# Two-way scan: one GpSimd multiplication for both states of a pair

## The chip, the cores and the metric

The kernel runs on one core of a Trainium2 chip. The metric is the time of one execution on the device in microseconds (us): the median of several executions. A profile is one further reading of one execution, with a start and a duration for every instruction. Its engines are called PE (TensorE, the matrix multiplier; PEld is its weight load), DVE (VectorE), ACT (ScalarE), POOL (GpSimd) and SP (SyncE, which here only issues DMAs). Its time is a span, from the first instruction to the last.

## The reference

The network has four layers on an input of 4 x 128 x 64 x 64: a sparse attention, a scan, a rank-one attention and a two-way scan. Only the last one concerns us. It flattens the input to a sequence of 16384 positions with 128 channels, widens them to 256 and runs a state-space recurrence with 16 states for each channel, once forwards and once backwards:

```python
dA = jnp.exp(jnp.einsum('bld,dn->bldn', delta, A))
dBu = jnp.einsum('bld,bln,bld->bldn', delta, Bm, u)
def step(h, inp):
    dA_l, dBu_l, C_l = inp
    h = dA_l * h + dBu_l
    y = jnp.einsum('bdn,bn->bd', h, C_l)
    return (h, y)
...
y = y + u * D
y = y * jax.nn.silu(z)
```

Here `delta` is a softplus of a projection of `u`, and `u` is a convolved and activated projection of the input. The sum of the two directions is normalised in groups, activated and added to the input. What the change touches is the product of `h` with its row of `C`, state by state, whose sum over the 16 states is `y`.

## The kernel before

`two_way_scan_layer` (from line 1312) cuts the sequence into 16 chunks of 1024 positions (`CH`) and goes over them 16 times forwards and 16 times backwards, so the chunk number `K` runs to 32 (`NK`). Each chunk has two tiles of 128 channels (`TI`), `e` 0 and 1. A chunk with one channel tile is a stage `S`; there are 64 (`NS`). A stage has 16 states, worked as 8 pairs (`PAIRS`); `r` is the pair's number in its stage, `P` its number in all, and a unit is one state of one stage. Every tile of a unit is 128 x 1024 in float32.

For each unit DVE runs one scan (`scan`, line 1965, profile line L1979) that takes a decay from ACT and an input from PSUM and writes the state into one of 4 slots of `h` (`HS`). POOL multiplies that slot by the unit's C row (`product`, line 1898, L1901), and PE adds the product up in PSUM (`add_pair`, line 1570, L1583). The C row comes by DMA from DRAM, spread over all partitions (`load_c`, line 1426, L1432), into one of 8 slots of `hc` (`CS`); POOL writes its product into that same slot. `h`, `decay` and `hc` are parts of one buffer, which the profile calls `l_ring`.

The engines follow lists written out by hand, and semaphores tie them together. What matters around the change:

- DVE, for each pair: the two scans, `even_input` of the next pair (line 1958, L1963), two copies of one column (`keep`, L1987). Behind pair 1 it also turns the stage before into `y` (`add_y`, L1947), and behind pair 3 it works on the next stage's `delta` (`soft_max`, L1939). Backwards, stages with `e` 1 have two `result` steps (L1954, L1956). A scan waits for `hc_done` to have reached `unit - HS + 1`, which is that the product of the unit four earlier, the last to use its slot of `h`, is done.
- POOL, for each pair: the product of the first unit, which waits for its C row and for its scan, then the same for the second. Behind pair 1 (`e` 1) it has `split_rest` (L1866), behind pair 2 `gating` of the stage before (L1896) and `soft_low` (L1875), behind pair 3 `soft_sum` (L1880), behind pair 4 `input_rate` (L1886), behind pair 5 (`e` 1) `split_last` (L1870). The last three but one prepare `delta` and `du` for the next stage.
- PE, for each pair P: `turn_back(P)` (L1566), the stage's pieces for that pair, the first half of `add_pair(P - 2)`, `broadcast_B(P + 1)` (line 1549, L1556), which fills the PSUM that `even_input(P + 1)` waits for, and the second half of `add_pair(P - 2)`. The pieces of pair 6 are `turn_du` (line 1535, L1539): eight transposes of the next stage's `du`, which wait for `input_rate`.
- SP issues the C rows in order; `load_c` of a unit waits until PE has added up the unit eight earlier. After the twelfth row of a stage (`q` 11) it issues `cross_delta` of the next stage (line 1435, L1439), which waits for `soft_sum`, and the rows of units 12 to 15 stand behind it.

Of the kernel before, what the change touches and what calls it, by code (L numbers as in the profile page):

```python
# [12 lines left out]
ALU = mybir.AluOpType  # L13
# [1298 lines left out]
def two_way_scan_layer(nc, x_dram, w, w3, conv3, sel, weights_in, retired, out):  # L1312
# [12 lines left out]
    HS, DS, CS, XS = 4, 4, 8, 4  # L1325
    ctx = ExitStack()
    with ctx:
# [12 lines left out]
        h, decay, hc = slots(0, HS), slots(HS, DS), slots(HS + DS, CS)  # L1340
# [38 lines left out]
        c_in = [sem(f"c_in_{i}") for i in range(CS)]  # L1379
        first_half_mm = sem("first_half_mm")  # L1380
        crossed_in = [sem(f"crossed_in_{i}") for i in range(2)]
        hc_done = sem("hc_done"); sum_mm = sem("sum_mm"); y_out = sem("y_out"); gated_ready = sem("gated_ready")
# [19 lines left out]
        with nc.Block() as block:  # L1402

            @block.gpsimd
            def _(pool):
                pool.sem_clear(retired)

        with nc.Block() as block:
# [452 lines left out]
            @block.gpsimd  # L1861
            def _(pool):
                def split_rest(K):
                    pool.wait_ge(part_ready, 2 * K + 1)
                    own = rest[0:PARTS * SEL, :]
                    nc.gpsimd.tensor_tensor(own, own, part[:], ALU.subtract).then_inc(rest_ready, 1)  # L1866

                def split_last(K):
                    pool.wait_ge(part_ready, 2 * K + 2)
                    nc.gpsimd.tensor_tensor(stack[:, K % 2, :], rest[0:PARTS * SEL, :], part[:],  # L1870
                                            ALU.subtract).then_inc(stack_ready, 1)

                def soft_low(T):
                    pool.wait_ge(exp_ln, 3 * T + 2)
                    nc.gpsimd.tensor_tensor(z3[:], z1[:], z3[:], ALU.subtract).then_inc(low_ready, 1)  # L1875

                def soft_sum(T):
                    pool.wait_ge(max_ready, T + 1)
                    pool.wait_ge(low_ready, T + 1)
                    nc.gpsimd.tensor_tensor(delta[:, T % 2, :], delta[:, T % 2, :], z3[:], ALU.add).then_inc(delta_ready, 1)  # L1880

                def input_rate(T):
                    K, e = divmod(T, TI)
                    pool.wait_ge(delta_ready, T + 1)
                    pool.wait_ge(u_out, 4 * K + 2 * e + 2)
                    nc.gpsimd.tensor_tensor(du[:, T % 2, :], delta[:, T % 2, :], u[:, K % 2, e, :],  # L1886
                                            ALU.mult).then_inc(du_ready, 1)

                def gating(S):
                    K, e = divmod(S, TI)  # L1890
                    pool.wait_ge(y_out, S + 1)
                    if forward(K):
                        pool.wait_ge(gate_out, 2 * S + 2)
                    else:
                        pool.wait_ge(gate_loaded, 16 * (S - NCH * TI) + 16)
                    nc.gpsimd.tensor_tensor(yg[:, S % 3, :], yg[:, S % 3, :], gate[:, e, :], ALU.mult).then_inc(gated_ready, 1)  # L1896

                def product(unit):
                    pool.wait_ge(c_in[unit % CS], 16 * (unit // CS) + 16)
                    pool.wait_ge(scan_done, unit + 1)  # L1900
                    nc.gpsimd.tensor_tensor(hc[:, unit % CS, :], h[:, unit % HS, :], hc[:, unit % CS, :],  # L1901
                                            ALU.mult).then_inc(hc_done, 1)

                split_rest(0)
                split_last(0)
                soft_low(0)
                soft_sum(0)
                input_rate(0)
                for P in range(NS * PAIRS):
                    S, r = divmod(P, PAIRS)  # L1910
                    product(2 * P)
                    product(2 * P + 1)
                    if r == 2 and S:
                        gating(S - 1)
                    if S % TI == 1 and S // TI + 1 < NK:
                        if r == 1:
                            split_rest(S // TI + 1)
                        if r == 5:
                            split_last(S // TI + 1)
                    if S + 1 < NS:  # L1920
                        if r == 2:
                            soft_low(S + 1)
                        if r == 3:
                            soft_sum(S + 1)
                        if r == 4:
                            input_rate(S + 1)
                gating(NS - 1)
# [323 lines left out]
```

## Time and profile before

| | us |
|---|---|
| median of 3 runs | 10350.09 |
| lowest and highest run | 10337.53, 10355.27 |
| span of the profiled execution | 10336.1 |
| PE busy in the span | 9223.6 |
| DVE busy | 8280.1 |
| ACT busy | 8167.7 |
| POOL busy | 6021.7 |

The profiled execution's own time on the device isn't given apart from its span; the three runs lie 1.4 to 19.2 us above that span. The busy times are sums over four layers that have different limits, so they don't tell what bounds the two-way scan. For that one reads its stretch alone: who waits for whom in it, and then one stage of it in order of time.

### The profile page before, as it was taken

Reading aid. Unit: us, or ns where it says so; the run is one execution under the profiler, and the core shown is the slowest. Engines: PE = TensorE matmul, PEld = TensorE weight load, DVE = VectorE, ACT = ScalarE, POOL = GpSimd, SP = SyncE. Lnnn points to the kernel's source line nnn. Section 1 sums busy time; section 2 is a strip of 40 time slices with the busy share of each in tenths; the row PEclk is TensorE's granted clock in tenths of the full one; section 3 lists DMA queues with packets and bytes.
Section 4 is the critical chain, followed back from the end, with each engine's and each line's share of the span. In section 5 each row is a group of like instructions: output and inputs, shape, how many; then the busy total and the mean of one; then the engine's idle time right before and its main releaser. Section 6 shows DMA issues by size and latency. Waiting matters only on the chain. (4 is left out here: it accounts for less than half of the span.)

```text
span 10336.1 us, 147095 instructions
## 1 busy us (share of the span) xinstructions
PE 9223.6 (89%) x50532; PEld 4656.2 (45%) x50532; DVE 8280.1 (80%) x7254; ACT 8167.7 (79%) x15277; POOL 6021.7 (58%) x3396
## 2 busy tenths in 40 slices
PE   9999999999888888888888899989999998888885
PEld 6767767777533333333333344433333333333332
DVE  7858858668499999999999811129999999999997
ACT  5646646556499999999999755559999999999995
POOL 0000000000099899899899600019999999999996
PEclk9999999999899999999999999999999999999997
DMA  0000000000055555555555400015656565656666
GB/s 39 0 1 0 0 1 0 0 0 0 16 175 182 185 180 180 184 182 180 185 179 181 132 8 8 8 51 187 199 195 201 193 198 193 199 194 199 195 200 226
DMA packets 338555, 1249.82 MB, mean 121 GB/s; under 512 B 39280, under 2 KB 39408, under 8 KB 334448
## 3 DMA queue, kind: packets, MB, share of 16 engines
q1 hardware_dynamic: 338032, 1243.13, 36.6%
q8 instruction: 294, 4.82, 0.2%
q14 instruction: 229, 1.88, 0.1%
HBM read 1144.40 MB, written 56.62 MB: 116 GB/s over the span
## 5 line engine op out<-in xcount | busy, mean ns | idle before, releaser
L1901 POOL TENSOR_TENSOR l_ring<-l_ring 128x1024 f32<-128x1024 f32 x1024 | 2453.6, 2426 | 154.6 <-DVE l_ring L1979 153.5
L996 POOL TENSOR_TENSOR l_hc<-l_h,l_hc 128x1024 f32<-128x1024 f32 x1024 | 2419.0, 2369 | 94.1 <-DVE l_h L1095 89.2
L1979 DVE TENSOR_TENSOR_SCAN l_ring<-l_ring,l_carry,l_ps 128x1024 f32<-128x1024 f32 x960 | 2199.3, 2332 | 1.0
L1095 DVE TENSOR_TENSOR_SCAN l_h<-l_decay,l_carry,l_ps 128x1024 f32<-128x1024 f32 x768 | 1754.6, 2331 | 18.6 <-ACT l_decay L866 7.0
L116 POOL COPY l_qm<-l_q 128x128 f32 x128 | 82.1, 643 | 2576.4 <-PE l_ps L188 2180.9
L882 ACT ACTIVATE l_xt<-l_duT,l_BT 128x128 f32<-128x128 f32 x4736 | 1441.2, 388 | 13.3 <-PE l_ps L698 13.2
L1791 ACT ACTIVATE l_xt<-l_duT,l_BT 128x128 f32<-128x128 f32 x4096 | 1247.1, 390 | 0.0
L1583 PE MATMUL l_ps<-l_ring,w_sb 64*64 64x512 f32 x8192 | 1187.1, 652 | 0.8 <-PE l_ps L1583 0.4
L715 PE MATMUL l_ps<-l_hc,w_sb 64*64 64x512 f32 x8192 | 1155.6, 635 | 2.3 <-POOL l_hc L996 1.8
L212 PE MATMUL l_ps<-l_attnT,l_vT 128*128 128x128 f32 x8192 | 1096.2, 277 | 1.3 <-ACT l_attnT L283 1.3
L212 PEld LDWEIGHTS l_ps<-l_attnT,l_vT 128*128 128x128 f32 x8192 | 1014.6, 192 | 138.0 <-issue 114.7
L188 PE MATMUL l_ps<-l_k,l_qm 128*128 128x512 f32 x2048 | 1053.8, 599 | 17.9 <-DVE l_E L395 17.9
L698 PE MATMUL l_ps<-w_sb,l_xt 128*128 128x128 f32 x4736 | 674.0, 286 | 272.9 <-DVE l_h L1095 222.4
L698 PEld LDWEIGHTS l_ps<-w_sb,l_xt 128*128 128x128 f32 x4736 | 525.1, 144 | 804.0 <-DVE l_h L1095 714.1
L1222 PE MATMUL l_ps<-l_E,l_hs 128*128 128x512 f32 x2048 | 880.0, 592 | 5.2 <-DVE l_hs L1288 5.2
L401 DVE SCALAR_TENSOR_TENSOR l_E<-l_relu,l_E 128x1024 f32<-128x1024 f32 x512 | 626.5, 1224 | 287.4 <-ACT l_E L276 287.4
L276 ACT ACTIVATE l_E<-l_E,l_offsets 128x1024 f32<-128x1024 f32 x512 | 587.0, 1147 | 290.6 <-DVE l_E L395 290.5
L270 ACT ACTIVATE l_relu<-l_ps,l_offsets 128x1024 f32<-128x1024 f32 x512 | 570.8, 1115 | 273.3 <-PE l_ps L188 271.6
L1249 ACT ACTIVATE l_E<-l_g,l_neg_max,l_f 128x4096 f32<-128x4096 f32 x128 | 486.4, 3800 | 379.8 <-PE l_ps L1222 367.9
L1566 PEld LDWEIGHTS l_ps<-w_sb,l_xt 128*128 128x128 f32 x4096 | 452.7, 144 | 583.4 <-DVE l_ring L1979 489.4
L1963 DVE TENSOR_TENSOR l_ps<-l_du,l_ps 128x1024 f32<-128x1024 f32 x512 | 620.3, 1211 | 116.4 <-PE l_ps L1556 115.1
L395 DVE TENSOR_TENSOR l_E<-l_relu,l_ps 128x1024 f32<-128x1024 f32 x512 | 624.0, 1219 | 87.1 <-ACT l_relu L270 86.9
(239 smaller groups left out, 15004.1 us busy)
## 6 DMA issues: line engine op xcount, KB each, us to landing
l_hc<-l_rows_dram SPq DMA_DIRECT2D x1024, 512.0 KB, 4.7
l_ring<-l_rows_dram SPq DMA_DIRECT2D x1024, 512.0 KB, 5.1
l_crossed<-l_delta SPq DMA_DIRECT2D x160, 256.0 KB, 3.8
l_gate_dram<-l_gate SPq DMA_DIRECT2D x32, 512.0 KB, 6.6
l_recon_dram<-l_recon SPq DMA_DIRECT2D x32, 512.0 KB, 6.6
l_gate<-l_gate_dram SPq DMA_DIRECT2D x32, 512.0 KB, 5.5
l_xw<-x_dram SPq DMA_DIRECT2D x30, 513.5 KB, 6.7
x_dram<-x SPq DMA_DIRECT2D x16, 512.0 KB, 2.6
```

The lines of the kernel that those rows point to most:

```text
L188: ins = nc.tensor.matmul(logits[c % 2][:, j * BANK:(j + 1) * BANK], qm[:, h, :], k[:, c * CH + j * BANK:c * CH + (j + 1) * BANK], start=Tr ...
L212: ins = nc.tensor.matmul(ps[:, bank, 0:128], vT[:, t * 128:(t + 1) * 128], attnT[:, g % 2, j * 128:(j + 1) * 128], start=t == 0, stop=t == ...
L698: ins = nc.tensor.transpose(state_bank(odd, hf)[:, t * 128:(t + 1) * 128], xt[:, (n + hf) % XS, t * 128:(t + 1) * 128], ident)
L715: ins = nc.tensor.matmul(ps[to, 4 + j, :], ident[own, own], hc[own, (2 * P + odd) % CS, half(j)], start=k == 0 and phase == 0, stop=k == P ...
L882: ins = nc.scalar.activation(into, own if odd else own[:, ::-1, :], ACT.Identity, scale=BT[:, p, blk, at:at + 1])
L996: nc.gpsimd.tensor_tensor(hc[:, unit % CS, :], h[:, unit % HS, :], hc[:, unit % CS, :], ALU.mult).then_inc(hc_done, 1)
L1095: nc.vector.tensor_tensor_scan(h[:, unit % HS, :], decay[:, unit % DS, :], odd_in if odd else even_in, before, ALU.mult, ALU.add).then_inc ...
L1222: ins = nc.tensor.matmul(ps[:, j, :], hs[:, s, :], E[:, s, j * BANK:(j + 1) * BANK], start=start, stop=stop)
L1583: ins = nc.tensor.matmul(ps[to, 4 + j, :], ident[own, own], hc[own, (2 * P + odd) % CS, half(j)], start=r == 0 and phase == 0, stop=r == P ...
L1791: ins = nc.scalar.activation(xt[:, (2 * P + hf) % XS, t * 128:(t + 1) * 128], duT[:, S % 2, 4 * hf + t, :], ACT.Identity, scale=BT[:, K % ...
L1901: nc.gpsimd.tensor_tensor(hc[:, unit % CS, :], h[:, unit % HS, :], hc[:, unit % CS, :], ALU.mult).then_inc(hc_done, 1)
L1979: nc.vector.tensor_tensor_scan(h[:, unit % HS, order], decay[:, unit % DS, order], x_now[:, order], before, ALU.mult, ALU.add).then_inc(sc ...
```

## The change

`product` takes a pair in place of a unit. It waits for both C rows and for the second scan of the pair, and multiplies two neighbouring slots of `h` by two neighbouring slots of `hc` in one instruction of 128 x 2048. At its end it raises `hc_done` by 2. The loop calls it once for each pair. Nothing else is touched; the pieces behind each pair stay where they are.

```diff
-                def product(unit):
-                    pool.wait_ge(c_in[unit % CS], 16 * (unit // CS) + 16)
-                    pool.wait_ge(scan_done, unit + 1)
-                    nc.gpsimd.tensor_tensor(hc[:, unit % CS, :], h[:, unit % HS, :], hc[:, unit % CS, :],
-                                            ALU.mult).then_inc(hc_done, 1)
+                def product(P):
+                    unit = 2 * P
+                    for i in range(2):
+                        pool.wait_ge(c_in[(unit + i) % CS], 16 * (unit // CS) + 16)
+                    pool.wait_ge(scan_done, unit + 2)
+                    own, c_rows = slice(unit % HS, unit % HS + 2), hc[:, unit % CS:unit % CS + 2, :]
+                    nc.gpsimd.tensor_tensor(c_rows, h[:, own, :], c_rows, ALU.mult).then_inc(hc_done, 2)
...
                 for P in range(NS * PAIRS):
                     S, r = divmod(P, PAIRS)
-                    product(2 * P)
-                    product(2 * P + 1)
+                    product(P)
                     if r == 2 and S:
                         gating(S - 1)
```

## Rows read from the trace of the kernel before

**Rows 1.** The page's first line.

```profile
span 10336.1 us, 147095 instructions
```

**Rows 2.** Stretches: us; busy PE, PEld, DVE, ACT, POOL; PE clock; DMA. Forward half.

```profile
7500.00:8000.00 500.00, 455.88 (x2475) 174.17 (x2468) 477.49 (x419) 493.12 (x974) 483.73 (x205) 0.97 0.59 195
...
7957.75:7959.67 1.92, 1.92 (x9) 0.31 (x9) 0.93 (x1) 1.92 (x5) 1.92 (x2) 0.50 1.01 416
```

**Rows 3.** Who waited for whom in the two-way scan: total us, times, longest.

```profile
PE l_ps L1539 <- POOL l_du L1886: 151.0, 61, 5.6
POOL l_ring L1901 <- DVE l_ring L1979: 149.3, 110, 6.8
...
DVE l_ps L1963 <- PE l_ps L1556: 115.1, 74, 7.9
```

**Rows 4.** The scans by line: duration in ns (min/median/max), first and last start.

```profile
L1979 DVE TENSOR_TENSOR_SCAN l_ring<-l_ring,l_carry,l_ps x960: 2311/2328/2349, 7045.1 to 10245.6; 128x1024 f32<-128x1024 f32 x192
```

**Rows 5.** DVE in order of time, one forward stage, pairs 2 to 7: start, us.

```profile
7929.81 4.57 DVE L1979 TENSOR_TENSOR_SCAN l_ring<-l_ring,l_carry,l_ps 128x1024 f32<-128x1024 f32 x2
...
7941.28 1.42 DVE L1939 SCALAR_TENSOR_TENSOR l_delta<-l_delta,l_z 128x1024 f32<-128x1024 f32 x1
...
7948.36 4.58 DVE L1979 TENSOR_TENSOR_SCAN l_ring<-l_ring,l_carry,l_ps 128x1024 f32<-128x1024 f32 x2
...
7954.10 4.58 DVE L1979 TENSOR_TENSOR_SCAN l_ring<-l_ring,l_carry,l_ps 128x1024 f32<-128x1024 f32 x2
7960.75 1.23 DVE L1963 TENSOR_TENSOR l_ps<-l_du,l_ps 128x1024 f32<-128x1024 f32 x1 [2.06 <-PE l_ps L1556]
...
7962.01 4.59 DVE L1979 TENSOR_TENSOR_SCAN l_ring<-l_ring,l_carry,l_ps 128x1024 f32<-128x1024 f32 x2
```

**Rows 6.** POOL in the same stage, in order of time.

```profile
7932.29 4.69 POOL L1901 TENSOR_TENSOR l_ring<-l_ring 128x1024 f32<-128x1024 f32 x2 [1.37 <-DVE l_ring L1979]
7936.93 2.36 POOL L1896 TENSOR_TENSOR l_yg<-l_yg,l_gate 128x1024 f32<-128x1024 f32 x1
...
7941.57 5.67 POOL L1901 TENSOR_TENSOR l_ring<-l_ring 128x1024 f32<-128x1024 f32 x2
...
7949.50 4.70 POOL L1901 TENSOR_TENSOR l_ring<-l_ring 128x1024 f32<-128x1024 f32 x2
...
7956.45 4.67 POOL L1901 TENSOR_TENSOR l_ring<-l_ring 128x1024 f32<-128x1024 f32 x2
7961.08 2.14 POOL L1870 TENSOR_TENSOR l_stack<-l_rest,l_part 96x1024 bf16<-96x1024 f32 x1
```

**Rows 7.** PE in the same stage, around the transposes of `du`.

```profile
7953.23 1.09 PE L1566 MATMUL l_ps<-w_sb,l_xt 128*128 128x128 f32 x8
7956.64 1.18 PE L1539 MATMUL l_ps<-w_sb,l_du 128*128 128x128 f32 x8 [2.32 <-POOL l_du L1886]
7957.75 1.99 PE L1583 MATMUL l_ps<-l_ring,w_sb 64*64 64x512 f32 x8
7959.67 1.04 PE L1556 MATMUL l_ps<-l_stack,sel 96*128 96x512 bf16 x2
```

**Rows 8.** POOL's groups by line: count, busy us, mean ns, idle before.

```profile
L994 POOL COPY l_carry<-l_h 128x1 f32<-128x1 f32 x768 | 146.2, 190 | 195.2 <-DVE l_h L1095 195.0
...
L956 POOL TENSOR_TENSOR l_usq<-l_u 128x1024 f32<-128x1024 f32 x16 | 30.4, 1902 | 125.0 <-ACT l_u L787 125.0
```

**Rows 9.** PE at two transposes of `du` in the backward half.

```profile
9147.79 1.06 PE L1539 MATMUL l_ps<-w_sb,l_du 128*128 128x128 f32 x8 [1.33 <-POOL l_du L1886]
...
9356.84 1.88 PE L1539 MATMUL l_ps<-w_sb,l_du 128*128 128x128 f32 x8 [2.57 <-POOL l_du L1886]
```

**Rows 10.** SP in the stage of rows 5, and the rows' landing times.

```profile
7952.41 15.58 SPq L1432 DMA_DIRECT2D l_ring<-l_rows_dram  x7
...
DMA to landing us min/median/max: 3.4/5.1/10.8
```

**Rows 11.** The last pair of the layer on POOL.

```profile
10245.81 4.69 POOL L1901 TENSOR_TENSOR l_ring<-l_ring 128x1024 f32<-128x1024 f32 x2 [1.07 <-DVE l_ring L1979]
```

## The prediction

> **What bounds the kernel now.** The change lies in the last layer, whose scans run from about 6939 us to 10248 us of a span of 10336.1 us [rows 1, 4]: 64 stages of some 51.7 us. First I read the busy times of one forward stretch [rows 2]. In 500 us ACT is busy for 493, POOL for 484, DVE for 477, PE for 456. Four engines are nearly full, so no busy share names the bound; the waits have to. Then the list of waits over the layer [rows 3]. Its line to look at is PE before the transposes of `du` (L1539), which waits 151.0 us in 61 cases for POOL's `input_rate` (L1886): 2.5 us in nearly every one of the 63 stages that prepare a next one. DVE in turn waits 115.1 us before `even_input` (L1963) for PE's broadcast (L1556). POOL waits 149.3 us for scans.
>
> One stage in order of time shows that these are one chain [rows 5 to 7]. POOL is idle for 1.37 us until the first scan of pair 2 ends, multiplies from 7932.29, and then has not a gap until `input_rate` is done at about 7956.45: the pairs 2, 3 and 4, and `gating`, `soft_low`, `soft_sum` and `input_rate` between them. PE, idle for 2.32 us, starts the transposes at 7956.64; behind them on its list stand a half of `add_pair` and the broadcast (7959.67); DVE, idle for 2.06 us, takes `even_input` at 7960.75, 4.30 us after POOL was done. From there DVE runs at its own pace to pair 2 of the next stage, where POOL has caught up and waits again. So a stage lasts for DVE's own stretch plus a stretch of POOL that starts at a scan of pair 2. Whatever lengthens POOL between that scan and `input_rate` lengthens every stage.
>
> **The change part by part.** *The later start.* The product of pair 2 now waits for the second scan. The pair's two scans start at 7929.81 and end at 7934.38 [rows 5]; one takes 2.33 us [rows 4], so the first ended at 7932.14 and POOL started 0.15 us behind it. It will start at 7934.53: 2.24 us later. Behind it on POOL stand `gating`, `soft_low` and everything to `input_rate`, and all of it moves. No DMA is issued by the moved step, and it passes no other queue.
>
> *One instruction for two.* From the start of pair 2 to the next piece POOL takes 4.64 us (7932.29 to 7936.93), from pair 5 to its next piece 4.63 [rows 6]. What merging saves isn't in the trace, since no POOL instruction there has 2048 columns. The nearest row to a fixed cost is a copy of a single column, 0.19 us [rows 8]; two products of 2.37 us that follow each other show 4.69 us [rows 6], so 0.05 us of it is hidden already. I take 0.14 us saved for each pair. The ends are 0.19 us (the whole column copy) and -0.05 us (the overlap is lost and nothing else won); nothing excludes the loss. A farther end is the one two-input product that ran faster, a tile times itself at 1.90 us [rows 8]; it is a rival below.
>
> The Trainium skill (GPSIMD Engine Reference, section Elementwise — side-by-side cycle accounting) measures a two-input addition of 2048 columns at 4497 ns on this engine. Against the 4.69 us of the row that would be an estimated saving of 0.19 us for each pair, and by it the sum below would be 107 us instead of 117. No run here shows such an instruction yet.
>
> *The walk through one stage*, with 0.14 us saved in each pair [rows 6]:
> - pair 2 starts at 7934.53, `gating` at 7934.53 + 4.50 = 7939.03;
> - `gating` and `soft_low` take 4.64 us (7936.93 to 7941.57): pair 3 starts at 7943.67;
> - pair 3 and `soft_sum` take 7.93 us (7941.57 to 7949.50), less 0.14: pair 4 at 7951.46. These 7.93 hold a stretch of 0.98 us (5.67 against 4.69 for two products), which lies beside DVE's `soft_max` at 7941.28 [rows 5]. After the change `soft_low` lies there; I let the stretch stand, since that too is a POOL operation with two inputs;
> - pair 4 and `input_rate` take 6.95 us, less 0.14: done at 7958.27, against 7956.45. The chain is 1.82 us later, which is 2.24 - 3 x 0.14.
>
> *The slots of `h`.* The scans of pair 5 now need the whole product of pair 3: it ends at 7943.67 + 5.67 - 0.14 = 7949.20, and those scans started at 7948.36 [rows 5], so they wait for about 0.9 us. The scans of pair 6 need pair 4, done at 7956.02, and start at about 7956.1 instead of 7954.10, 2.0 us late. This isn't paid on top: DVE would be through with pair 6 at 7960.7, and PE's broadcast comes at 7959.67 + 1.82, so `even_input` starts at 7962.57 all the same. Of that shift DVE waits 2.0 us before scans, where it waited for nothing, and still some 2 us before `even_input`. The scans of the next pair 0 need pair 6: pair 5 from 7958.27, `split_last` at 7962.77, pair 6 from 7964.9 to 7969.4. Those scans come a pair later than pair 7 (7962.01 + 1.82 + 5.75 = 7969.6), so 0.2 us of cover is left; with nothing saved in a pair the cover is gone and costs 0.2 us.
>
> *Its end.* By the next pair 2 POOL has more time than before, since the stage is longer, and waits for the scan again. So the shift is paid once in each stage, and 61 of 63 show that they wait on this chain [rows 3]: 63 x 1.82 = 114.7 us. The last pair of the layer started at 10245.81 behind its first scan [rows 11]; it starts 2.24 us later and saves 0.14, and everything after it is a chain: 2.1 us. Sum: 117 us.
>
> *TensorE's clock.* PE's idle time before the transposes grows from 2.32 us to some 3.3, as `turn_back` before it moves only by 0.9 with the scans of pair 5 [rows 7]. The granted clock is 0.97 over the long stretch, and 0.50, the lower of its two levels (1.2 against 2.4 GHz), in the 1.92 us behind the transposes, where the sums take 1.99 us and the broadcast 1.04 [rows 2, 7]. The eight transposes themselves take 1.06, 1.18 and 1.88 us in rows where PE had waited 1.33, 2.32 and 2.57 us [rows 7, 9], so both levels occur there. Transposes all at the lower level add 0.70 us to a stage, 44 us in 63; all of it at the upper level gives back 0.1 us of the transposes and half of the sums and the broadcast, 1.6 us together, or 50 us if the forward half had it. I take 0, as I have rows for either.
>
> Against the profiled execution's span of 10336.1 us the sum gives 10453 us. The median of the runs stands 14 us above that span, which I take to be launch, end and spread; the prediction for it is 10350 + 117 = 10467 us, 1.1% more.
>
> *The second C row.* A pair waits for two rows. Those of units 12 and 13 stand on SP behind `cross_delta`, which waits for `soft_sum`; the one for unit 13 goes out at 7952.41 and lands 5.1 us later, 10.8 at most [rows 10]. With `soft_sum` 2.24 - 0.28 = 1.96 us later it lands at 7959.5, at most 7965.2; pair 6 starts at 7964.9, or 7962.8 in stages without `split_last`. So the usual landing is hidden, and the slowest one costs POOL up to 2.4 us in stages where pair 6 has 2.3 us to spare before the next scans: nothing.
>
> **The rivals.**
> - *The long instruction is much cheaper.* The chain breaks even where merging saves 2.24 / 3 = 0.75 us in each pair. At the pace of the 1.90 us row it would save 4.64 - 3.80 = 0.84 us; each stage would then win 0.28 us, 63 of them 18 us, less 2: some 10334 us, not slower. For it: POOL's time for 1024 columns isn't one number in the trace. Against it: that row reads one tile twice, and every product with two tiles takes about 2.35 us. Chance 0.05.
> - *ACT is the bound of the forward half* and the wait of PE there is slack. ACT is idle for 7 us of 500 [rows 2]. Then only the 32 backward stages pay: 58 + 2 us, 10410 us. Against it: DVE's wait at 7960.75 was ended by PE, and PE's by POOL [rows 5, 7]. Chance 0.06.
> - *The new waits before scans stop ACT.* ACT fills a slot of `decay` when the scan four units earlier is through. With DVE held up for 2.0 us in pairs 5 and 6, ACT is held up as well, and in the forward half it has little to spare: 0.7 us of a stage of 51 [rows 2], and the 1.82 us by which the stage grows. If nothing of its idle time lies where those waits fall, it comes up to 2.0 us late to the next pairs, in 32 stages: 64 us more, 10531 us. It decides from the point where ACT's waits in a stage pass 2.5 us. Against it: ACT runs ahead of DVE, and the wait moves both alike. Chance 0.06.
> - The forecast, with its bounds, has the remaining 0.83.
>
> **How the numbers follow.** With the savings' ends the sum is 63 x (2.24 - 0.57) + 2 = 107 us to 63 x (2.24 + 0.15 + 0.2) + 2 = 165 us; the clock's ends add or take some 45 to 50. They will hardly all fall on one side: I take 65 to 180 us, 10415 to 10530 us, for the forecast's own range and for the range at all, since the rivals beyond it hold less than 0.2. About 0.2% (21 us) is what a measurement of this kernel can tell from no change. The first rival lies within it or below; so faster 0.03, same 0.05, slower 0.92.
>
> **What would show it.** Right: POOL starts each L1901 at least 0.15 us behind a second scan; one L1901 takes about 4.55 us; DVE's scans (L1979) wait for POOL, some 2 us in each stage and 120 us in all, where they waited for nothing; its wait before L1963 stays near 115 us; PE waits some 3.3 us before L1539, 200 us in all; the stage is near 53.5 us. Wrong: a product of pairs at 3.9 us or less; waits of L1901 for a DMA; L1539 no longer released by POOL; or ACT without idle time in the forward half.

## The result, and the profile after

| | before | after |
|---|---|---|
| median, us | 10348.85 | 10493.2 |
| ratio to before (95% interval) | | 1.0141 (1.0129 to 1.0153) |
| span of the profiled execution, us | 10336.1 | 10487.8 |

The change costs 144 us. The forecast was 117, slower, and the time lies in its range. The page's first line and its rows for the merged product and for the scans (line, operation, count; busy us, mean ns; idle before, and who ended it):

```profile
span 10487.8 us, 146583 instructions
...
L1904 POOL TENSOR_TENSOR l_ring<-l_ring 128x2048 f32<-128x2048 f32 x512 | 2324.9, 4546 | 374.3 <-DVE l_ring L1980 355.9
...
L1980 DVE TENSOR_TENSOR_SCAN l_ring<-l_ring,l_carry,l_ps 128x1024 f32<-128x1024 f32 x960 | 2199.6, 2333 | 112.0 <-POOL l_ring L1904 111.3
```

The same two groups in the kernel before:

```profile
L1901 POOL TENSOR_TENSOR l_ring<-l_ring 128x1024 f32<-128x1024 f32 x1024 | 2453.6, 2426 | 154.6 <-DVE l_ring L1979 153.5
...
L1979 DVE TENSOR_TENSOR_SCAN l_ring<-l_ring,l_carry,l_ps 128x1024 f32<-128x1024 f32 x960 | 2199.3, 2332 | 1.0
```

POOL works 129 us less than before and waits 220 us more. The scans, which had waited for next to nothing (1.0 us), now wait 111 us for POOL. The list of waits of the whole layer, to be laid beside [rows 3]:

```profile
POOL l_ring L1904 <- DVE l_ring L1980: 351.1, 217, 9.8
...
PE l_ps L1539 <- POOL l_du L1886: 215.8, 64, 4.5
DVE l_ps L1964 <- PE l_ps L1556: 153.6, 73, 7.9
...
DVE l_ring L1980 <- POOL l_ring L1904: 117.7, 110, 1.2
```

One forward stage of the same kind as in [rows 5 to 7], first POOL from pair 2 to pair 5 in order of time (start, us):

```profile
7874.05 4.55 POOL L1904 TENSOR_TENSOR l_ring<-l_ring 128x2048 f32<-128x2048 f32 x1 [1.53 <-DVE l_ring L1980]
7878.55 2.39 POOL L1896 TENSOR_TENSOR l_yg<-l_yg,l_gate 128x1024 f32<-128x1024 f32 x1
7880.88 3.35 POOL L1875 TENSOR_TENSOR l_z<-l_z 128x1024 f32<-128x1024 f32 x1
7884.20 4.52 POOL L1904 TENSOR_TENSOR l_ring<-l_ring 128x2048 f32<-128x2048 f32 x1
...
7891.00 4.54 POOL L1904 TENSOR_TENSOR l_ring<-l_ring 128x2048 f32<-128x2048 f32 x1
...
7897.80 4.54 POOL L1904 TENSOR_TENSOR l_ring<-l_ring 128x2048 f32<-128x2048 f32 x1
```

Then DVE in that stage, pair 2, `soft_max`, and the three places where it waits:

```profile
7869.30 4.58 DVE L1980 TENSOR_TENSOR_SCAN l_ring<-l_ring,l_carry,l_ps 128x1024 f32<-128x1024 f32 x2
...
7880.78 1.24 DVE L1940 SCALAR_TENSOR_TENSOR l_delta<-l_delta,l_z 128x1024 f32<-128x1024 f32 x1
...
7888.86 4.58 DVE L1980 TENSOR_TENSOR_SCAN l_ring<-l_ring,l_carry,l_ps 128x1024 f32<-128x1024 f32 x2 [1.11 <-POOL l_ring L1904]
...
7895.67 4.59 DVE L1980 TENSOR_TENSOR_SCAN l_ring<-l_ring,l_carry,l_ps 128x1024 f32<-128x1024 f32 x2 [0.99 <-POOL l_ring L1904]
7902.85 1.23 DVE L1964 TENSOR_TENSOR l_ps<-l_du,l_ps 128x1024 f32<-128x1024 f32 x1 [2.59 <-PE l_ps L1556]
```

And PE at the transposes of `du`:

```profile
7893.50 1.09 PE L1566 MATMUL l_ps<-w_sb,l_xt 128*128 128x128 f32 x8 [0.61 <-DVE l_ring L1980]
7897.99 1.94 PE L1539 MATMUL l_ps<-w_sb,l_du 128*128 128x128 f32 x8 [3.40 <-POOL l_du L1886]
7899.86 1.98 PE L1583 MATMUL l_ps<-l_ring,w_sb 64*64 64x512 f32 x8
7901.78 1.04 PE L1556 MATMUL l_ps<-l_stack,sel 96*128 96x512 bf16 x2
```

The end of pair 2's second scan is 7873.88. POOL starts 0.17 us behind it, and `input_rate` is done, by the next start, at 7897.80, which is 23.92 us behind; in the stage of the kernel before it was 7956.45 - 7934.38 = 22.07 [rows 5, 6]. PE then needs 7902.85 - 7897.80 = 5.05 us until `even_input` can start, against 4.30. Read from every inner stage in the same way, as a mean over 60 of them (the stages 2 to 61; ends taken from start and duration):

| us, mean of a stage | before | after | difference |
|---|---|---|---|
| end of pair 2's second scan to end of `input_rate` (POOL) | 22.17 | 24.05 | +1.88 |
| from there to `even_input` of pair 7 (PE) | 4.11 | 4.67 | +0.56 |
| from there to the end of pair 2's second scan in the next stage (DVE) | 25.47 | 25.41 | -0.06 |
| the stage | 51.75 | 54.13 | +2.38 |

Below, the first three rows are called POOL's part, PE's part and DVE's stretch. 63 x 2.38 us is 150 us, and the two spans differ by 151.7. So the loss has two parts: POOL's later chain, 118 us, and PE's part of it, 35 us. In the second part PE does the same work, but more slowly: of its 0.56 us the transposes take 0.33 (1.38 to 1.71 in the mean), the sums behind them 0.24 and the broadcast 0.09, and the waits between them are 0.10 shorter. The granted clock of a stretch of 6 us in the stage shown is 0.51, the third figure from the end of this line:

```profile
7897.00:7903.00 6.00, 5.01 (x22) 2.27 (x26) 3.41 (x3) 5.61 (x14) 6.00 (x3) 0.51 0.85 343
```

The lower clock was there before as well, but later: in [rows 7] the transposes still ran in 1.18 us and only the work behind them was slow. Transposes above 1.5 us occur in 20 of the 60 stages before and in 43 of them after.

### The profile page after: what moved, and what is told of

Read it like the earlier page. It is cut to its first block and busy times, and to the rows that moved or that the text cites. A ratio compares the mean times of both kernels' runs of the same rounds, so it can differ in the third digit from the quotient of the medians.

```text
span 10487.8 us, 146583 instructions
## 1 busy us (share of the span) xinstructions
PE 9264.6 (88%) x50532; PEld 4667.6 (45%) x50532; DVE 8276.6 (79%) x7254; ACT 8189.8 (78%) x15277; POOL 5955.6 (57%) x2884
## 5 line engine op out<-in xcount | busy, mean ns | idle before, releaser
L1904 POOL TENSOR_TENSOR l_ring<-l_ring 128x2048 f32<-128x2048 f32 x512 | 2324.9, 4546 | 374.3 <-DVE l_ring L1980 355.9
L698 PE MATMUL l_ps<-w_sb,l_xt 128*128 128x128 f32 x4736 | 674.2, 286 | 273.3 <-DVE l_h L1095 222.3
L1566 PE MATMUL l_ps<-w_sb,l_xt 128*128 128x128 f32 x4096 | 569.4, 283 | 146.4 <-DVE l_ring L1980 143.4
```

The costliest lines, as they stand in the source:

```text
L698: ins = nc.tensor.transpose(state_bank(odd, hf)[:, t * 128:(t + 1) * 128], xt[:, (n + hf) % XS, t * 128:(t + 1) * 128], ident)
L1566: ins = nc.tensor.transpose(odd_bank(hf)[:, t * 128:(t + 1) * 128], xt[:, (2 * P + hf) % XS, t * 128:(t + 1) * 128], ident)
L1904: nc.gpsimd.tensor_tensor(c_rows, h[:, own, :], c_rows, ALU.mult).then_inc(hc_done, 2)
```

## The experiments

The theory is the one of the prediction: a stage is DVE's own stretch plus the chain from pair 2's scan through POOL to `input_rate` and through PE to `even_input`; the second scan's wait makes the chain longer. Its rivals were that the merged instruction itself costs, by freeing two slots of `h` only at its end, and for PE's part, that it isn't the clock. All times are medians, beside runs of the kernel before on the same chip (10342 to 10345 us).

### The later start alone, without merging

```diff
-                    pool.wait_ge(scan_done, unit + 1)
+                    pool.wait_ge(scan_done, unit - unit % 2 + 2)
```

> The kernel before with two products for each pair, but both wait for the pair's second scan: the later start alone, without the merging. Theory (the chain from pair 2's scan to input_rate sets the stage): POOL starts 2.25 us later and nothing is saved, so 2.25 us, and about 0.55 us of slower TensorE clock behind a longer idle time, in each of 63 stages, 2 us at the end: 178 us, some 10527 us (10505 to 10545), slower than the changed kernel. Rival (what costs is that a pair's two slots of h come free together, at the end of one long instruction): here they come free one by one, so 10350 to 10380 us.

Measured: 10517.2 us, ratio 1.0167 (1.015 to 1.0184), 24 us above the changed kernel. The stage's POOL part is 24.37 us, 2.20 more than before, and PE's 4.73. The list of waits:

```profile
PE l_ps L1539 <- POOL l_du L1886: 300.7, 64, 4.9
DVE l_ps L1963 <- PE l_ps L1556: 282.7, 66, 7.9
```

With two instructions, slots that come free singly and only the start changed, the loss is all there, and larger. So the loss is the later start, and the merging as such earns: (24.37 - 24.05) x 63 = 20 us, close to the difference of the two medians.

### Six slots of h

```diff
-    HS, DS, CS, XS = 4, 4, 8, 4
+    HS, DS, CS, XS = 6, 4, 8, 4
```

> The changed kernel with 6 slots of h in place of 4, so that no scan has to wait for the product two pairs earlier. Theory: DVE's 111 us of waits before scans vanish, but the chain through input_rate is the same and DVE waits that much longer before even_input (from 154 us to some 260): 10493 us, give or take 15. Rival (those 111 us are the loss): some 10380 us.

Measured: 10489.7 us, ratio 1.0141 (1.0124 to 1.0158): the same as the changed kernel. DVE's groups:

```profile
L1980 DVE TENSOR_TENSOR_SCAN l_ring<-l_ring,l_carry,l_ps 128x1024 f32<-128x1024 f32 x960 | 2199.1, 2332 | 0.9
L1964 DVE TENSOR_TENSOR l_ps<-l_du,l_ps 128x1024 f32<-128x1024 f32 x512 | 620.1, 1211 | 284.5 <-PE l_ps L1556 283.5
```

The 111 us before scans are gone and stand before `even_input` instead. The most visible new wait of the changed kernel costs nothing; it only shows where DVE spends a delay that comes by another way.

### Pair 2 alone as two products

```diff
-                    product(P)
+                    if r == 2:
+                        single(2 * P)
+                        single(2 * P + 1)
+                    else:
+                        product(P)
```

Here `single` is the old product of one unit, behind its own scan.

> The changed kernel, but the product of pair 2 of each stage is again two instructions, the first behind the first scan; the other seven pairs stay merged. Theory: the chain starts as before and saves 0.14 us in pairs 3 and 4, so each stage is 0.28 us shorter than before: some 10333 us (10320 to 10350), and DVE's 111 us of waits for POOL before scans are gone. Rival (the merged release of h costs in every pair): seven eighths of the loss stay, some 10475 us.

Measured: 10457.5 us, ratio 1.0109 (1.0092 to 1.0126). This missed. In the stages without `split_rest` all is as expected: POOL's part is 21.9 us, and the median stage is 51.2 us forwards and 50.3 backwards. In the others pair 1, merged, ends later, `split_rest` behind it too, and pair 2's first product starts 1.1 us late. That doesn't explain their medians of 54.7 and 58.9 us. What does is `soft_max`. One such stage, POOL and then DVE:

```profile
7969.64 2.38 POOL L1875 TENSOR_TENSOR l_z<-l_z 128x1024 f32<-128x1024 f32 x1
7971.97 4.53 POOL L1904 TENSOR_TENSOR l_ring<-l_ring 128x2048 f32<-128x2048 f32 x1
7977.66 2.34 POOL L1880 TENSOR_TENSOR l_delta<-l_delta,l_z 128x1024 f32<-128x1024 f32 x1 [1.16 <-DVE l_delta L1950]
```

```profile
7970.66 6.92 DVE L1950 SCALAR_TENSOR_TENSOR l_delta<-l_delta,l_z 128x1024 f32<-128x1024 f32 x1
```

An operation of 1.2 us has lasted 6.92, until 1.1 us behind the end of the POOL instruction that ran. Here the second theory was formed: `soft_max`, which has both inputs in SBUF, gets no turn while a POOL instruction runs, so a longer one holds it up longer, and `soft_sum` behind it on POOL as well.

### Pairs 0 to 2 as two products

Against the kernel of the last section:

```diff
-                    if r == 2:
+                    if r < 3:
```

> The changed kernel with pairs 0, 1 and 2 of each stage as two products again, so that split_rest behind pair 1 ends in time for pair 2's first product; pairs 3 to 7 are merged. With pair 2 alone as two products this holds in the stages without split_rest (21.87 us from pair 2's second scan to the end of input_rate), and in the others pair 2 starts 1.1 us late and DVE's soft_max then takes 6.9 us in place of 1.4. Theory: all stages are now like the first sort, 0.28 us shorter than before, some 10331 us (10315 to 10350). Rival (what merges pairs 3 to 7 costs in the stages with split_rest for another reason): stays at 10440 us or above.

Measured: 10339.4 us, ratio 0.9996 (0.9987 to 1.0006). POOL's part is 22.00 us, and `soft_max` is short again in all but 6 of the 64 stages (min/median/max in ns):

```profile
L1950 DVE SCALAR_TENSOR_TENSOR l_delta<-l_delta,l_z x64: 1416/1444/5519, 6929.0 to 10183.1; 128x1024 f32<-128x1024 f32 x64
```

So the five pairs behind pair 2 can be merged at no loss, where pair 2 starts in time behind its first scan. There is no gain in it either: POOL's part is 0.17 us shorter than before, and the stage isn't (51.85 us against 51.75).

### gating behind pair 6, in the kernel before and in the changed one

```diff
-                    if r == 2 and S:
-                        gating(S - 1)
...
+                    if r == 6 and S:
+                        gating(S - 1)
```

> The changed kernel with gating moved in the same way, behind pair 6. Theory: from pair 2's second scan to the end of input_rate 24.05 - 2.33 = 21.7 us, less than the 22.17 of the kernel before; PE's idle time before the transposes falls with it. Some 10330 us (10300 to 10360): the whole loss is back, although every pair is still one instruction behind its second scan. Rival (the merged release or the second wait of each pair costs by itself): 10440 to 10490 us.

> The kernel before (two products for each pair) with gating moved from behind pair 2 to behind pair 6, out of the stretch of POOL between pair 2's scan and input_rate. Theory (that stretch sets the stage): it gets 2.3 us shorter, DVE's waits before even_input at pair 7 (1.8 us in a stage) and PE's before the transposes go. Forward stages then meet ACT, which is busy for 50.6 of their 51.3 us, so 0.6 us each there and 1.7 us in the backward ones: about 75 us less than before, some 10270 us (10230 to 10300). Rival (the stage is bound by POOL's whole work, whatever its order): no gain, 10345 us.

Measured: with merged pairs 10342.8 us, ratio 1.0001 (0.9991 to 1.001). Taking 2.3 us out of the chain gives the whole 144 us back, with every pair still merged and behind its second scan. POOL's part is 21.74 us, PE's 4.08, and PE's wait before the transposes is near that of [rows 3]:

```profile
PE l_ps L1539 <- POOL l_du L1886: 135.0, 63, 2.3
```

The time is that of the kernel before although POOL's part is 0.43 us shorter than there. DVE's own stretch takes that back: it is 25.94 us in place of 25.47, mostly because the scans now wait for POOL's products, 27 us in all.

In the kernel before the same move gave 10329.4 us, ratio 0.9986 (0.9976 to 0.9996), where 10270 was expected: a miss. In half of its stages POOL's part is 19.8 us, as meant; in the others POOL comes late to pair 2, by 0.4 to 1.3 us, and `soft_max` meets a running product:

```profile
L1939 DVE SCALAR_TENSOR_TENSOR l_delta<-l_delta,l_z x64: 1215/1458/4836, 6925.1 to 10159.2; 128x1024 f32<-128x1024 f32 x64
```

24 of 59 inner stages have a `soft_max` above 2 us, with a mean of 3.8. Backwards they are the 14 stages with two `result` steps and one more, and there the loss is plain: those 14 take 55.4 us in place of 53.2, the other 16 take 49.5 in place of 51.4, so those stages lose what the others gain. POOL's part isn't what is lost, since it is 20.4 us there, still below the 22.2 before. PE hardly waits for POOL before the transposes any more, 5.4 us in all within the layer where it was 145.4, and it waits longer for scans before the broadcast (96.8 us in the kernel before):

```profile
PE l_ps L1556 <- DVE l_ring L1979: 163.5, 116, 6.0
```

So with the chain shortened by this much, it no longer sets these stages: DVE's own work does, and what `soft_max` takes longer is paid there. Forwards a stage gained 0.3 us (51.2 to 50.9), close to the expected 50.6 of ACT's work.

### Where soft_max falls: pair 3 as two products or as one

Both have `gating` behind pair 6 and pairs 0 to 2 as two products; they differ in pair 3.

```diff
-                    if r < 3:
+                    if r < 4:
```

> gating behind pair 6, pairs 0 to 3 as two products each, pairs 4 to 7 merged. Theory: the short stretch of POOL of the kernel with gating late (19.8 us from pair 2's second scan to the end of input_rate, 0.14 less for the merged pair 4), without its bad stages: there POOL came late to pair 2 (in half of the stages, by 0.3 to 1.0 us), no POOL instruction ended within 0.6 us of soft_max's start, and soft_max took 3.8 us in place of 1.4. The merged pairs 4 to 7 take 0.6 us of work off POOL in a stage, so POOL is in time, and the two single products of pair 3 put a POOL boundary 0.3 us behind soft_max's start. Forward stages meet ACT (50.6 us of work), backward ones DVE (50.5): some 10275 us (10250 to 10310), faster than both kernels. Rival (it makes no difference where soft_max falls): 10330 us, as with gating late alone.

> The same, but pair 3 merged as well. Theory: pair 3's one instruction now runs from 4.9 to 9.4 us behind pair 2's second scan, over soft_max's start at 6.9, and no POOL instruction ends within 0.6 us of it; so soft_max takes 3.5 us or more in every stage, soft_sum behind it on POOL waits, and 2 us or more of the gain are lost in each: 10330 us or more, at least 50 us above the kernel with pair 3 as two products. Rival (soft_max's length has another cause): as that kernel, less 0.14 us in each stage.

Measured: pair 3 as two products 10299.3 us, ratio 0.9954 (0.9941 to 0.9968), faster than both kernels; pair 3 merged 10461.9 us, ratio 1.0112 (1.0097 to 1.0127). One stage of the first, POOL and DVE:

```profile
7926.35 2.36 POOL L1875 TENSOR_TENSOR l_z<-l_z 128x1024 f32<-128x1024 f32 x1
7928.68 5.67 POOL L1909 TENSOR_TENSOR l_ring<-l_ring 128x1024 f32<-128x1024 f32 x2
...
7930.69 1.43 DVE L1950 SCALAR_TENSOR_TENSOR l_delta<-l_delta,l_z 128x1024 f32<-128x1024 f32 x1
```

And of the second:

```profile
7972.19 4.54 POOL L1904 TENSOR_TENSOR l_ring<-l_ring 128x2048 f32<-128x2048 f32 x1 [1.00 <-DVE l_ring L1990]
7977.90 2.35 POOL L1880 TENSOR_TENSOR l_delta<-l_delta,l_z 128x1024 f32<-128x1024 f32 x1 [1.17 <-DVE l_delta L1950]
...
7973.18 4.64 DVE L1950 SCALAR_TENSOR_TENSOR l_delta<-l_delta,l_z 128x1024 f32<-128x1024 f32 x1
```

Where pair 3 is two products, the first of them ends about 0.3 us after `soft_max`'s start, DVE gets its turn there, and the second product is the one that waits (5.67 us for two). Where it is one, DVE stands until 7976.7 and is done at 7977.82. Over all stages (min/median/max in ns; first with two products, then with one):

```profile
L1950 DVE SCALAR_TENSOR_TENSOR l_delta<-l_delta,l_z x64: 1214/1440/4471, 6928.3 to 10133.1; 128x1024 f32<-128x1024 f32 x64
```

```profile
L1950 DVE SCALAR_TENSOR_TENSOR l_delta<-l_delta,l_z x64: 2446/4631/4764, 6929.0 to 10294.1; 128x1024 f32<-128x1024 f32 x64
```

With two products 17 of the 64 are still above 2 us, 3.3 us in the mean, which may be why the time is 10299 and not the 10275 expected; with one all 64 are. One instruction in place of two, 163 us: merging can cost a third party that has nothing to do with the pair. In the changed kernel itself this doesn't happen, since `gating` ends 0.1 us behind `soft_max`'s start (7880.88 against 7880.78) and `soft_low` takes the wait.

### PE kept busy ahead of the transposes

Extra matmuls, into PSUM that the transposes then overwrite, five of them in one kernel and four in the other:

```diff
+                        for _ in range(5):
+                            nc.tensor.matmul(V, ident, taps[:].rearrange("p k d -> p (k d)")[:, 0:BANK], start=True,
+                                             stop=True)
                         turn_du(S + 1, 0)
```

> The changed kernel with five extra matmuls of 128x512 on PE ahead of the transposes of du, into PSUM that the transposes overwrite: they fill some 3 of the 3.4 us in which PE waits for POOL. Theory (the part of the loss that isn't POOL's later start is TensorE's clock, which falls behind that idle time): with PE busy the granted clock stays at 1.0, and the time from input_rate's end to even_input falls from 4.68 to about 2.9 us: 63 x 1.8 = 113 us less, some 10380 us. Rival (that time is fixed by the list of work on PE, or by contention): no gain, 10493 us or a little more.

> The changed kernel with four extra matmuls on PE ahead of the transposes of du in place of five. The five took 4.46 us and held the transposes up by 0.77 us beyond their usual 0.14 behind input_rate, with the clock at 1.00 throughout. Four take 3.57 us. If they end just as input_rate does (3.4 us of idle time to fill), the time from input_rate to even_input is 2.8 to 2.9 us: 10412 - 63 x 0.7 = some 10368 us (10355 to 10390). Rival (the clock falls when even a little idle time is left): 10412 us or more.

Measured with five: 10412.4 us, ratio 1.0064 (1.0047 to 1.0081), 81 us below the changed kernel by doing more. PE in one stage, and the granted clock over it:

```profile
7983.05 4.46 PE L1637 MATMUL l_ps<-l_taps,w_sb 128*128 128x512 f32 x10
7987.35 1.04 PE L1539 MATMUL l_ps<-w_sb,l_du 128*128 128x128 f32 x8
7988.31 1.09 PE L1583 MATMUL l_ps<-l_ring,w_sb 64*64 64x512 f32 x8
7989.33 0.61 PE L1556 MATMUL l_ps<-l_stack,sel 96*128 96x512 bf16 x2
```

```profile
7983.00:7990.00 7.00, 7.00 (x34) 3.16 (x36) 4.91 (x6) 6.28 (x14) 7.00 (x3) 1.00 0.91 334
```

The clock stays at its upper level (2.4 GHz), and transposes, sums and broadcast take 1.04, 1.09 and 0.61 us in place of 1.94, 1.98 and 1.04. POOL's part is 24.07 us, as in the changed kernel. That PE's part of the loss is the clock is shown by this. The gain was smaller than expected because the five matmuls are recorded as ten and take 4.46 us, not 3; the transposes start 0.91 us behind `input_rate` in the mean, in place of 0.15, and PE's part is 3.54 us.

With four it is 2.90 us, as expected, but the time is 10434.1 us, ratio 1.0091 (1.0074 to 1.0108), where 10368 was expected. Who DVE waits for, with five and then with four:

```profile
DVE l_ring L1983 <- POOL l_ring L1907: 126.6, 124, 1.2
DVE l_ps L1967 <- PE l_ps L1556: 77.5, 67, 3.7
DVE l_yg L1951 <- PE l_ps L1583: 30.5, 34, 5.8
```

```profile
DVE l_ring L1983 <- POOL l_ring L1907: 156.8, 177, 1.2
DVE l_yg L1951 <- PE l_ps L1583: 48.6, 54, 6.2
DVE l_ps L1967 <- PE l_ps L1556: 40.7, 65, 7.9
```

The broadcast comes earlier, and DVE then waits at pair 7's scans for POOL's product of pair 5 (31 us in 56 stages; 0.1 us with five), so the earlier broadcast buys little; this is a slot of `h` that does bind. And `add_y` waits 18 us longer: with four, the lower clock shows up in pair 0 of the next stage in nearly half of the stages, where it hardly does with five. These sums account for 12 of the 22 us between the two, and `soft_max`, 93 us in all against 87, for 6 more; where the rest lies, and why PE's clock falls there, is open.

## Why the prediction was right, and where it was off

- **The bound.** Right. The chain through `input_rate` sets the stage: shortening it gives everything back (10342.8 us), and taking away the visible waits at the scans gives nothing (10489.7). It does so by little, though: in the kernel before the same shortening gave 13 us, as other work then set the stage.
- **The later start**, 2.24 us: POOL starts 0.17 us behind the second scan, where it started 2.09 us ahead of its end, so 2.26; 2.20 in the run that changes nothing else.
- **The saving of a pair**, 0.14 us: from pair 2 to `gating` POOL takes 4.50 us (7874.05 to 7878.55) against 4.64 [rows 6]. Right to the hundredth, and 4.65 against 4.51 in the mean of 60 stages. What it was taken from, the copy of one column, was a stand-in; that it fits so well is in part luck. The Trainium skill's 4497 ns for an addition of 2048 columns (GPSIMD Engine Reference, Elementwise — side-by-side cycle accounting) is met by this spacing; the recorded duration is 4546 ns.
- **The walk.** 1.82 us forecast, 1.88 measured, 118 us for 115. `soft_low` took over the stretch beside `soft_max` as foreseen: 3.35 us in place of 2.37.
- **The slots of h.** Waits of 0.9 and 1.1 us were forecast, 1.11 and 0.99 are there, 118 us in all for 120; that they aren't paid on top is what six slots show.
- **The clock**, 0: this is the term that was mis-sized. PE's idle time was seen rightly (3.3 us, measured 3.40), but from rows of either level I took no effect on the mean. In the changed kernel the lower level (1.2 GHz) is the rule there: the transposes take 1.94 us in the stage shown, above 1.5 us in 43 of 60 stages, and the mean of PE's part rises by 0.56 us, 35 us in 63 stages. My upper bound, all the transposes slow, was 44; it left out that the sums and the broadcast could get slower too, which is 0.33 us of the rise. With this term the sum is 118 + 35 + 2 us for the end, less 4 for DVE's stretch (63 x 0.06), 151 us against 151.7 in the spans.
- **DVE's wait before `even_input`**, forecast to stay at 115 us, rose to 154: the same term.
- **The rivals.** A much cheaper long instruction: no, 4.5 us. ACT as the forward bound: no, forward stages grew by 2.5 us, more than backward ones. ACT stopped by the new waits: no, the stretch after `even_input` is as long as before. The wait for a second C row: the profile puts 6.4 us in 4 cases down to it, but in each of them POOL started 0.17 us behind the second scan, as everywhere; so it cost nothing.

## What to carry to other kernels

Find the one place in a repeated stage where an engine starts from a wait and then works without a gap up to something another engine waits for; a delay at that start is paid in every repetition, while merging two instructions earned 0.14 us here. So merge only those that lag behind their inputs anyway, and keep single the ones that start a chain. Then look at what runs on other engines beside the longer instruction: pair 3 lags behind its scans too, and merging it cost 163 us in one of the kernels here. A new wait that shows up large in the profile may cost nothing: give the engine more of what it waits for, as six slots did here, before believing it.

## What the runs showed of the hardware that was not expected

- A POOL instruction that reads SBUF holds up a DVE operation with two SBUF inputs to its end. `soft_max` lasted 1.24 us where a POOL instruction ended 0.1 us behind its start, 1.43 us at 0.3 us, 4.64 us where one product of 4.54 us had begun 1.0 us before. `even_input`, which has one input in PSUM, is 1.2 us throughout. The Trainium skill (SBUF — State Buffer, Who interferes with whom) says that two such instructions take the shared ports as an exclusive lock for a whole instruction. The runs agree, with one thing to add: in the stage of 6.92 us a POOL instruction ended 1.4 us behind `soft_max`'s start (7972.02 against 7970.66), and yet the next one on POOL went ahead. Over the twelve traces, counting the POOL ends that the next POOL instruction followed at once, DVE got its turn at 588 of 596 that came within 0.6 us of `soft_max`'s start and at 6 of 53 that came later. What decides there wasn't tried.
- PE doing 4.5 us of work for nobody made the kernel 81 us faster, because the work behind it ran at the upper clock, in 1.04, 1.09 and 0.61 us in place of 1.94, 1.98 and 1.04. 0.9 us less of it gave 22 us of that back.
